# Features in four pieces between the sides of the count loop, and one one-hot row per side on GpSimd

**Trace summary.** One profiled execution on the slowest core, in us unless ns is written; L12 is line 12 of the kernel. 1 busy time (PEld: TensorE's weight loads), 2 busy tenths in 40 slices (PEclk: granted clock), 3 DMA queues, 4 the chain that ended last, 5 costly groups with the idle time before them and its releaser, 6 DMA issues.

```text
span 999.1 us, 25250 instructions
## 1 busy us (share of the span) xinstructions
PE 866.4 (87%) x6156; PEld 464.7 (47%) x6157; DVE 869.9 (87%) x2328; ACT 450.1 (45%) x1689; POOL 450.2 (45%) x485
## 2 busy tenths in 40 slices
PE   2588887999519999998999899998999999899988
PEld 1344443344204464545545354544646454554546
DVE  6766667886509999999999999999999999999992
ACT  6688888732251252615324261614425261533423
POOL 1212211000074755656566665656675564656600
PEclk7599999899759979799899989999898979989977
DMA  9000000032478878878898878888888887888810
GB/s 173 3 0 1 0 0 0 1 121 102 159 213 286 309 269 273 282 251 310 263 328 285 288 263 276 285 271 293 298 310 277 266 285 241 320 260 327 276 24 11
DMA packets 59458, 204.85 MB, mean 205 GB/s; under 512 B 20116, under 2 KB 20180, under 8 KB 54908
## 3 DMA queue, kind: packets, MB, share of 16 engines
q0 software_dynamic: 27616, 109.14, 33.1%
q1 hardware_dynamic: 22504, 88.84, 25.6%
q10 hardware_dynamic: 9268, 6.19, 2.2%
HBM read 194.83 MB, written 9.30 MB: 204 GB/s over the span
## 4 chain that ended last, share of the span: by engine, by line
DVE 28%; DVEq 23%; issue 18%; DMA 11%; PE 8%; POOL 7%; ACT 3%; ACTq 0%; POOLq 0%; SPq 0%
DVE q_mem L918 16%; DVEq L910 11%; DMA x_mem<-h_rows,src_now 10%; POOL x_mem L530 7%; DVEq L913 5%; DVEq L918 3%; DVE x_mem L753 3%; PE psum L1232 2%; PE psum L1315 2%; PE psum L1243 2%; DVEq L339 1%; PE psum L1334 1%; PE psum L1229 1%; ACT x_mem L1053 1%; ACT hot_mem L1032 1%
## 5 line engine op out<-in xcount | busy, mean ns | idle before, releaser
L918 DVE TENSOR_TENSOR q_mem<-x_mem 128x448 f32 (+2 forms) x1296 | 674.2, 589 | 33.3 <-DMA x_mem<-h_rows,src_now 30.3
L530 POOL DMA_INDIRECT x_mem<-h_rows,src_now x323 | 392.8, 1216 | 242.6 <-issue 154.7
L1334 PE MATMUL psum<-q_mem,hot_mem 128*32 128x352 f32 x3230 | 352.2, 513 | 42.3 <-DVE q_mem L918 39.3
L1144 ACT ACTIVATE S<-psum,laid 128x32 f32<-128x32 f32 (+1 forms) x799 | 148.5, 326 | 256.7 <-PE psum L1334 256.7
L1334 PEld LDWEIGHTS psum<-q_mem,hot_mem 128*32 128x32 f32 x3230 | 125.0, 118 | 207.3 <-issue 145.3
L1315 PEld LDWEIGHTS psum<-S,place 128*128 128x128 f32 x1576 | 191.6, 201 | 31.7 <-issue 31.7
L1315 PE MATMUL psum<-S,place 128*128 128x32 f32 x1576 | 198.6, 286 | 0.0
L1349 PE MATMUL psum<-dst_rel,iota_f 128*32 128x323 f32 x464 | 137.0, 439 | 0.0
L753 DVE TENSOR_SCALAR x_mem<-x_mem 128x320 bf16<-128x320 f16 x323 | 77.3, 297 | 42.4 <-issue 42.3
L1243 PE MATMUL psum<-x_mem,hot_mem 128*128 128x320 bf16 x323 | 69.4, 335 | 27.2 <-DVE x_mem L753 17.2
L1349 PEld LDWEIGHTS psum<-dst_rel,iota_f 128*32 128x32 f32 x464 | 52.0, 112 | 80.3 <-issue 77.3
(11 more groups left out here) (230 smaller groups left out, 468.7 us busy)
## 6 DMA issues: line engine op xcount, KB each, us to landing
x_mem<-in_edge_attr SPq DMA_DIRECT2D x60, 768.0 KB, 7.5
x_mem<-in_edge_attr SPq DMA_DIRECT2D x35, 1024.0 KB, 5.6
x_mem<-h_rows,src_now POOLq DMA_INDIRECT x323, 5.8
out<-acc POOLq DMA_DIRECT2D x12, 256.0 KB, 4.2
h_rows<-x_mem ACTq DMA_DIRECT2D x9, 320.0 KB, 2.5
x_mem<-in_x SPq DMA_DIRECT2D x1, 2304.0 KB
out<-x_mem ACTq DMA_DIRECT2D x9, 256.0 KB
x_mem<-in_L_gnn_W SPq DMA_DIRECT2D x1, 1024.0 KB, 13.0
```

The costliest lines, as they stand in the source:

```text
L530: pool.indirect_dma_start(x1[:, j * TB + t, :], None, h2_dram[:, :], bass.IndirectOffsetOnAxis(ap=now, axis=0)).then_inc(landed, 16)
L918: return nc.vector.tensor_tensor(q[s % RING_Q][:, 0:tiles, p % PG:p % PG + 1, :], x1_segs[:, first:first + tiles, ds(a, 1), :], x2_segs[:, ...
L1144: last = nc.scalar.activation(S[:, p * U:(p + 1) * U], sums, ACT.Copy, scale=coef[:, p:p + 1])
L1334: last = nc.tensor.matmul(ps[s % G][side * M:(side + 1) * M, 0:n * U], hot[:, j * TB + k, :], q[s % RING_Q][:, k, 0:n, :].rearrange("p n u ...
```

**Timings so far.**

| | before |
|---|---|
| median of 3 runs | 1001.04 us (1000.02 to 1002.58) |
| profiled execution, its own time | 1000.74 us |
| its span | 999.1 us |
| busy: PE / DVE / ACT / POOL | 87% / 87% / 45% / 45% |
| first and last key one-hot start | 39.1 us and 181.6 us |

**Task.**

```python
h = relu(layernorm(x))                                  # 1250 x 512
h = h @ W.T + b                                         # layer one's features
deg = segment_sum(ones, src);  dis = rsqrt(deg)
x = x + relu(segment_sum((dis[src] * dis[dst])[:, None] * h[src], dst))
h = relu(layernorm(x))
# layer two: 64 paths (i1, i2, i3) over 16 segments of 32 features
contrib[e, n] = coef[n] * h[src[e]][i1[n]] * edge_attr[e][i2[n]]
x = x + segment_sum(contrib added up by i3, dst)
```

**Patch.** The features' steps no longer frame a turn's counts but stand between its sides: the transposes behind the first side, the bias and the first of four products behind the second, two products behind the third, the last behind the fourth. ScalarE's three feature steps stand behind its row one-hots of the first and second side. GpSimd makes the last row one-hot of each side, in all turns, and copies the item's row numbers for that. ScalarE makes three row one-hots of a side in the ten turns with features and four in the other two; VectorE makes those between. VectorE's loop runs over the first ten items, and the other two are written out.

```diff
-    ROWS_A = 5
+    ROWS_F, ROWS_A = [3] * S4, [4] * S4
@@ GpSimd, key_turn
-                pool.wait_ge(key_step, 5)
+                nc.gpsimd.tensor_copy(rows_now[:, 0:n], src_row[:, cols]).then_inc(key_step, 1)
+                pool.wait_ge(key_step, 6)
                 for s in range(S4):
                     pool.wait_ge(hots_ready, turn * TI + (at[s + 1] if n == TI else TI))
                     pool.sem_inc(pool_steps, 1)
                     side = slice(at[s], at[s + 1])
                     nc.gpsimd.tensor_tensor(keys[:, side], keys_next[:, side], clamped[:, side], ALU.add).then_inc(keys_ready, 1)
+                    pool.wait_ge(hots_used, turn * TI + (SIDE_AT[S4 - 1] if s == 0 else TI + at[s - 1]))
+                    pool.sem_inc(pool_steps, 1)
+                    nc.gpsimd.tensor_scalar(row_hot[s % 2][:, sizes[s] - 1, :], iota_h[:, 0:P], rows_now[:, at[s + 1] - 1:at[s + 1]],
+                                            None, ALU.is_equal).then_inc(last_rows_ready, 1)
                 pool.wait_ge(keys_ready, turn * S4 + S4)
+                pool.wait_ge(last_rows_ready, turn * S4 + S4)
@@ VectorE, key_hot_turn
-                        if t >= ROWS_A:
+                        if rows_a[s] <= t < sizes[s] - 1:
                             nc.vector.tensor_scalar(row_hot[s % 2][:, t, :], iota_h[:, 0:P], src_row[:, ds(item * TI + n, 1)],
                                                     None, ALU.is_equal)
@@
-            with dve.Fori(0, ITEMS - 1) as item:
-                item_turns(dve, item, turn_count, lambda w, turn, at: key_hot_turn(item, w, turn, at, NORMAL), bases=True)
-            item_turns(dve, ITEMS - 1, turn_count, lambda w, turn, at: key_hot_turn(ITEMS - 1, w, turn, at, LAST_ITEM), bases=True)
+            with dve.Fori(0, C) as item:
+                item_turns(dve, item, turn_count, lambda w, turn, at: key_hot_turn(item, w, turn, at, NORMAL, ROWS_F), bases=True)
+            feature_turns = dve.snap(**all_turns(turn_count))
+            for item in range(C, ITEMS - 1):
+                item_turns(dve, item, turn_count, lambda w, turn, at: key_hot_turn(item, w, turn, at, NORMAL, ROWS_A), bases=True)
+            item_turns(dve, ITEMS - 1, turn_count, lambda w, turn, at: key_hot_turn(ITEMS - 1, w, turn, at, LAST_ITEM, ROWS_A), bases=True)
@@ ScalarE, row_hot_turn (the feature steps wait for the same semaphores, now counted by turn)
-                    n = min(ROWS_A, sizes[s])
+                    n = min(rows_a[s], sizes[s] - 1)
...
+                    if features and s == 0:
+                        normalise(turn)
+                    elif features and s == 1:
+                        saved_chunk = chunk("saved_chunk", turn, C)
+                        save_features(turn, hw[:, ds(saved_chunk, 1), :].rearrange("p c d -> p (c d)"))
+                        save_transposed(turn)
             with act.Fori(0, C) as item:
-                normalise(item)
-                item_turns(act, item, turn_count, lambda w, turn, at: row_hot_turn(item, w, turn, NORMAL))
-                save_features(item)
-                save_transposed(item)
+                item_turns(act, item, turn_count, lambda w, turn, at: row_hot_turn(item, w, turn, NORMAL, ROWS_F, True))
@@ TensorE, count_turn
                     pe.wait_ge(rows_ready, turn * S4 + (s + 1))
+                    pe.wait_ge(last_rows_ready, turn * S4 + (s + 1))
                     pe.wait_ge(counts_added, turn * S4 + (s + 1))
...
+                    if features and s == 0:
+                        transpose_features(turn)
+                    elif features:
+                        if s == 1:
+                            multiply_bias(turn)
+                        multiply_features(turn, *[(0, 1), (1, K - 1), (K - 1, K)][s - 1])
             with pe.Fori(0, C) as item:
-                transpose_features(item)
-                item_turns(pe, item, turn_count, lambda w, turn, at: count_turn(turn, NORMAL))
-                multiply_features(item)
+                item_turns(pe, item, turn_count, lambda w, turn, at: count_turn(turn, NORMAL, True))
```

More of the change, by code:

```diff
@@ L213, in gnn_layers_kernel @@
         bias_b = in_x1.take(D)
-        for_counts = in_x1.take(4 * COLS + 4 * TI)
+        for_counts = in_x1.take(4 * COLS + 5 * TI)
         in_counts = Carve(for_counts)
@@ L223, in gnn_layers_kernel @@
         keys_next = in_counts.take(TI)
+        rows_now = in_counts.take(TI)
         span = in_x1.take(2 * SIDES)
@@ L297, in gnn_layers_kernel @@
         hw_summed, hw_saved, rows_ready = sem("hw_summed"), sem("hw_saved"), sem("rows_ready")
-        hots_ready, hots_used = sem("hots_ready"), sem("hots_used")
+        hots_ready, hots_used, last_rows_ready = sem("hots_ready"), sem("hots_used"), sem("last_rows_ready")
         counts_b_ready, deg_max_ready, deg_max_known = sem("counts_b_ready"), sem("deg_max_ready"), sem("deg_max_known")
@@ L741, in add_counts, with key_hot_turn @@
                                         ALU.add).then_inc(counts_added, 1)
-            def key_hot_turn(item, window, turn, at, sizes):
+            def key_hot_turn(item, window, turn, at, sizes, rows_a):
                 first = offsets(sizes)
@@ L775, in _ @@
             dve.wait_ge(g_ready, 2)
-            dve.wait_ge(hw_saved, C + 1)
+            dve.wait_ge(hw_saved, feature_turns + 1)
             def pack_paths():
@@ L1009, in _, with chunk, save_features, normalise @@
             turn_count = counter(act, "act_turn0")
-            def save_features(c):
-                act.wait_ge(hw_summed, c + 1)
-                to = hw[:, c, :] if isinstance(c, int) else hw[:, ds(c, 1), :].rearrange("p c d -> p (c d)")
+            def chunk(name, turn, last):
+                r = act.alloc_register(name)
+                act.reg_alu(r, turn, last, ALU.min)
+                return act.snap(r, donate=True, min_val=0, max_val=last)
+            def save_features(turn, to):
+                act.wait_ge(hw_summed, turn + 1)
+                act.sem_inc(scalar_steps, 1)
                 nc.scalar.activation(to, ps[7], ACT.Copy).then_inc(hw_saved, 1)
-            def normalise(c):
-                act.wait_ge(h1_transposed, c + 1)
+            def normalise(turn):
+                act.wait_ge(h1_transposed, turn + 1)
+                act.sem_inc(scalar_steps, 1)
+                c = chunk("normal_chunk", turn, C - 1)
                 nc.scalar.activation(h1, xs[:, ds(c, 1), :].rearrange("p c d -> p (c d)"), ACT.Relu,
                                      bias=shift[:, ds(c, 1)], scale=rstd[:, ds(c, 1)]).then_inc(h1_ready, 1)
-            def save_transposed(c):
-                act.wait_ge(h1_transposed, c + 2)
-                act.wait_ge(hw_summed, c + 1)
+            def save_transposed(turn):
+                act.wait_ge(h1_transposed, turn + 2)
+                act.sem_inc(scalar_steps, 1)
                 nc.scalar.activation(h1T, ps[6], ACT.Copy).then_inc(h1T_ready, 1)
-            def row_hot_turn(item, window, turn, sizes):
+            def row_hot_turn(item, window, turn, sizes, rows_a, features=False):
                 first = offsets(sizes)
@@ L1037, in row_hot_turn @@
                                          bias=1.0).then_inc(rows_ready, 1)
+                    if features and s == 0:
[4 more added lines that the diff above has]
+                        save_transposed(turn)
             with act.Fori(0, C) as item:
-                normalise(item)
-                item_turns(act, item, turn_count, lambda w, turn, at: row_hot_turn(item, w, turn, NORMAL))
-                save_features(item)
-                save_transposed(item)
+                item_turns(act, item, turn_count, lambda w, turn, at: row_hot_turn(item, w, turn, NORMAL, ROWS_F, True))
+            feature_turns = act.snap(**all_turns(turn_count))
+            save_features(feature_turns, hw[:, C, :])
             for item in range(C, ITEMS - 1):
-                item_turns(act, item, turn_count, lambda w, turn, at: row_hot_turn(item, w, turn, NORMAL))
-            item_turns(act, ITEMS - 1, turn_count, lambda w, turn, at: row_hot_turn(ITEMS - 1, w, turn, LAST_ITEM))
-            save_features(C)
+                item_turns(act, item, turn_count, lambda w, turn, at: row_hot_turn(item, w, turn, NORMAL, ROWS_A))
+            item_turns(act, ITEMS - 1, turn_count, lambda w, turn, at: row_hot_turn(ITEMS - 1, w, turn, LAST_ITEM, ROWS_A))
             total = act.snap(**all_turns(turn_count))
@@ L1218, in _, with transpose_features @@
             turn_count = counter(pe, "pe_turn0")
-            def transpose_features(c):
-                pe.wait_ge(h1_ready, c + 1)
-                pe.wait_ge(h1T_ready, c + 1)
+            def transpose_features(turn):
+                pe.wait_ge(h1_ready, turn + 1)
+                pe.wait_ge(h1T_ready, turn + 1)
                 for k in range(K):
@@ L1225, in transpose_features, with multiply_bias, multiply_features, count_turn @@
                 last.then_inc(h1_transposed, 1)
```

(14 more changed lines are left out.)

**Forecast.** The prediction took VectorE to set the count loop's pace. Added rows of 6.4 us, less 0.7 for item 10's idle stretch and 1 for TensorE waits, gave +4.7 us: 1005.8 us, range 1002.5 to 1011.

**Outcome.** Change in run time: +1.4%.

| | before | after |
|---|---|---|
| median | 999.6 us (10 runs, 997.28 to 1002.58) | 1012.84 us (10 runs, 1010.35 to 1017.55) |
| ratio to before | | 1.0136 (95% interval 1.0115 to 1.0157) |
| span of the profiled execution | 999.1 us | 1012.5 us |
| count loop, first key one-hot to the reduction behind it | 144.45 us | 156.12 us |
| from that reduction to the end | 815.5 us | 817.4 us |

The kernel became slower by 1.36%, about 13.2 us, and 11.67 us of that lie in the count loop. The loop's time is the difference of two rows of each trace (39.09 to 183.54 us, and 39.01 to 195.13 us), so it comes from one profiled execution of each kernel.

What follows compares the result with a forecast made beforehand.

Steps and rivals of the forecast that it cites:

- VectorE sets the pace of the loop: Count loop: VectorE makes 11 of 27 one-hot rows instead of 7 in ten turns, 0.16 us each, adding 6.4 us.
- The features lie off VectorE's path: Count loop: turns with features start 12.10 us apart; cutting features up frees TensorE and ScalarE time VectorE does not wait for.
- The idle stretch holds no wait: Between turns VectorE stands still about 3.5 us without a visible wait; item 10, now unrolled, should give back 0.7 us.
- Some of the 2.5 us of VectorE's waits for TensorE may go: TensorE held VectorE up for 2.5 us in three places; 1 us of that was taken as given back.
- GpSimd has slack: GpSimd's new one-hot rows were put at nothing; possible disturbance of VectorE by them only made the range lean upwards.
- The stages behind the loop start later by the same: Behind the count loop: stages start later by the loop's predicted growth of 4.7 us, with no further loss added.
- The strongest way to no loss: Ten idle stretches, partly an unnamed wait behind features, fall from 3.48 to 2.78 us, giving about 999.5 us; within-0.3% chance 0.13.

**Why the prediction was right in its direction and short by 8.5 us.**

**What happened.** Nearly all of the loop's loss lies in the ten turns with features, which took 134.80 us instead of 123.26, 11.5 us more. The main cause is where the features' products were put: a bias and a first product stand on TensorE ahead of the counts of the turn's third side and make them end late. With all four products put back behind the last side, and the rest of the change kept, the ten turns took 128.38 us, so 6.4 of the 11.5 us were gone. The end of these counts matters since VectorE's queue must pass their addition before it loads the next item's registers: from that end to the next turn's first key one-hot it was 4.98 to 5.04 us before and 4.83 to 4.90 us after, between any two turns with features. The counts ended 7.1 us behind a turn's first key one-hot in seven of the ten turns before (7.8 to 7.9 us in the rest) and 8.5 to 8.8 us behind it after.

The other 5.1 us stay with the products put back, and go with VectorE's own longer work: VectorE there came to the addition 0.9 to 1.05 us behind the end of the counts, so TensorE no longer held it. Over the whole loop VectorE is busy for 9.55 us more: 7.0 us by 40 added row one-hots (their distances to the next start, idle time left out, sum to 20.49 us instead of 13.44), 1.9 us by key one-hots that are stretched beside GpSimd's (72.57 us instead of 70.65) and 0.6 us by the additions (20.33 us instead of 19.75), which grew as much where GpSimd made no rows. Not all of this is loss, since what VectorE does for the last side lies within the fixed time. With VectorE's added rows alone on the kernel before, 48 of them, the loop took 8.5 us more; with GpSimd's rows alone 2.5 us more. About 1.5 us more were lost behind the loop, where TensorE ran at a lower clock.

**The parts do not add up, and that belongs to the cause.** In the ten feature turns the features in pieces alone cost 8.1 us, VectorE's added rows alone 7.7 us and GpSimd's rows alone 2.4 us, 18.2 us together against 11.5 us for the change: TensorE's late counts and VectorE's longer work lie side by side in the same part of a turn, and whichever ends later sets the turn. So taking either away gives back less than it costs alone. With the four rows a turn taken off VectorE again, the loop fell by only 4.3 us: VectorE's busy time fell by 6.47 us, and its idle time rose by 2.17 us. With the products put back behind the last side it fell by 3.4 us, with 6.4 us gained in the feature turns and a new wait of 2.86 us behind them. With the features' steps and VectorE's rows both put back, which leaves the kernel before with GpSimd's rows, 2.5 us of the 11.67 us were left.

**Point by point:**

- *VectorE sets the pace of the loop, and four added rows in ten turns cost 6.4 us at 0.16 us each.* The price was right: 7.0 us of VectorE's time for the 40 rows, and with the added rows alone 0.57 us a turn (12.67 us instead of 12.10). The pace was VectorE's before the change; after it TensorE's late counts held the turn as well.
- *The features lie off VectorE's path, and cutting them up frees time that it does not wait for.* The first half was right of the kernel before, whose turns with and without features had the same VectorE work. What failed is the step from there to the change: work that fits into TensorE's free time behind a turn was taken to fit between the sides too. A bias and a product that hold TensorE for 2.3 us ahead of the third side's counts (138.93 to 141.25 us) made them end when VectorE wanted to add them, 0.14 us ahead of the addition instead of about 0.7 us. With the products behind the last side again, 6.4 us came back. Slack is a matter of place, not of a turn's sum.
- *The idle stretch holds no wait, and item 10's falls by 0.7 us.* The stretch ahead of item 10, now written out, fell only from 3.46 to 3.33 us, since the level had risen: between feature turns the stretches took 3.77 to 4.00 us instead of 3.46 to 3.49 (3.86 us the first), and all eleven in the loop 41.12 us instead of 37.89. They are mostly five register loads, which take about as long in both kernels, and what counts is how early VectorE's queue gets to them. Before, it did while a key one-hot was still to be done; after, it was held at the addition of the third side's counts until TensorE was done, and the loads began when VectorE had nothing left to do. With the products behind the last side the stretch was 3.09 to 3.26 us instead of 3.99.
- *Some of the 2.5 us of VectorE's waits for TensorE may go, with item 10 about 1 us beyond its 0.7.* Those at the additions fell to 1.1 us, and a new one of 0.3 us came ahead of a row one-hot; in all VectorE's idle time outside the stretches fell by 1.1 us, about what I took.
- *GpSimd has slack, and I add nothing for its rows.* Wrong. Its own time is off the path, but a key one-hot of 0.29 us took 0.41 us beside a GpSimd one-hot, and with GpSimd's rows alone VectorE was busy for 3.6 us more, with as many instructions, and the loop 2.5 us longer. The Trainium skill, "SBUF — State Buffer", section "Who interferes with whom", says that VectorE in a two-port mode and GpSimd share a pair of ports, which whoever issues first gets for its whole instruction while the other is fully blocked. The trace agrees that the two slow each other (GpSimd's one-hot 0.80 us beside VectorE, 0.62 us while it was idle), but VectorE lost about 0.12 us to an instruction of 0.80 us that had begun before its own, and its one-hot ended before GpSimd's did, which is not a block for the whole of it. That this one-hot runs in a two-port mode no run here shows; for its cost the measurement decides.
- *The stages behind the loop start later by the same.* Nearly: they took 1.9 us more. The 44 filling matmul instructions behind the loop took 13.61 us instead of 12.14, with a granted clock of 0.69 instead of 1.00 in their first 5 us, and the sums behind them began 1.47 us later. In the last turn TensorE had stood still for 2.49 us ahead of its first count and then for 0.28 to 0.39 us ahead of each later group. Such pauses alone do not explain it: with VectorE's added rows alone TensorE stood still in the same places for 2.62 us and then for 0.20 to 0.55 us, and the 44 instructions took 12.14 us at a granted clock of 1.00. The cause stays open.
- *The strongest way to no loss: the idle stretches are partly an unnamed wait behind the features, and they shrink.* They did not shrink. Of the ten behind turns with features the first and the last fell by 0.1 us each (3.86 to 3.77 us and 3.46 to 3.33 us), the other eight rose from about 3.48 us to between 3.81 and 4.00 us, and what they wait behind is the third side's counts.

VectorE's time as measured, against the prediction's sum of 6.4 - 0.7 - 1 us (which from 1001.04 us gives 1005.7 and not 1005.8): 7.0 for the rows, 1.9 for the stretched key one-hots and 0.6 for the additions, both put at nothing, 3.2 for the longer idle stretches, put at -0.7, less 1.1 for VectorE's other idle time in the loop (40.61 less 37.89 us before, 42.73 less 41.12 after), and 1.5 behind the loop, put at nothing, make 13.1 us, against 13.2 us measured. This sum says where VectorE's time went, not what each part of the change would give back. The direction came out right on the rows; that the pieces cost as much again was not foreseen.

**What stays open.** How much of the 6.4 us is due to the products' place and how much to TensorE's lower clock is not told apart: in the change nine of the ten feature turns ran at a granted clock of 0.87 or 0.88, and 0.95 is the mean over the ten with the products put back (0.89 in the change). The one turn at 1.00, the first, had its third side's counts end 8.55 us behind its first key one-hot, no earlier than the second (8.50 us). Why the clock was lower is not shown. The features in pieces with three or four rows on ScalarE but without GpSimd's were not tried.

**What to carry to other kernels.**

Where one engine sets the pace, work moved off the others is worth nothing, and instructions moved onto it count nearly in full: read its busy time over the exact stretch before and after. A sum of busy and idle time does not yet say what a part of the change costs; put that part back alone and see how much comes back. An idle stretch that waits for nothing can still depend on another engine, through how early the queue behind it gets there; look for the last wait that the queue passes ahead of the stretch. When background work is cut up, check each piece against the slack at its own place, since a piece ahead of the one result that the pacing engine wants next is a delay, however idle the engine is over the whole turn.

**What the hardware showed that I had not expected.**

- A register load from SBUF costs VectorE's queue about 0.71 us with its register work (0.30 us of load and 0.20 us of register operations among it), so five ahead of a turn are 3.5 us, about as long as 15 key one-hots at 0.23 us each (six in 1.36 us).
- From TensorE's end of the third side's counts to the next turn's first key one-hot it was 4.83 to 5.05 us between all feature turns of eight kernels, whatever VectorE had left to do; an idle stretch whose length varied from 3.09 to 4.04 us was the rest of this fixed time.
- The view of waits named GpSimd for seven of twelve idle stretches and "issue" for five; the chain in order of time showed the same register loads in either.
- A one-hot of 128x128 takes GpSimd 0.60 to 0.94 us and VectorE 0.24 us, and a GpSimd one costs VectorE 0.12 to 0.26 us where they meet, so the four GpSimd rows of a turn are not free for it. With GpSimd's rows alone VectorE's 3.58 us, less 0.7 us in the additions, are about 0.06 us for each of 48, since about half of them fall into VectorE's idle stretch.
